# Reordering one slot's GpSimd additions, gates and a weight's low half in a four-layer block network

**Trace summary.** The page is one execution under the profiler, slowest core; times in us unless marked ns, Lnnn a source line. Parts: engine busy times, 40 slices in busy tenths (PEclk is TensorE's granted clock), DMA queues, the critical chain, the costliest instruction groups (busy, mean ns, idle before and its releaser), DMA issues. The chain is left out here.

```text
span 2364.2 us, 34451 instructions
## 1 busy us (share of the span) xinstructions
PE 2339.5 (99%) x11146; PEld 1953.5 (83%) x11146; DVE 1614.0 (68%) x2938; ACT 1332.9 (56%) x2319; POOL 1516.3 (64%) x1637
## 2 busy tenths in 40 slices
PE   9999999999999999999999999999999999999998
PEld 7888888888888888878888888888888888888886
DVE  3677777777777777878887756665566756574545
ACT  5666766676667666656555544444444444444443
POOL 3476876677667867768888845555555556455544
PEclk9999999999999999999999999999999999999999
DMA  7244454445444453246767656463465454454342
GB/s 258 50 99 107 102 140 112 102 103 139 112 107 107 109 125 103 86 139 205 257 206 221 219 188 215 159 188 144 176 188 179 164 180 154 164 195 168 141 158 76
DMA packets 410545, 357.24 MB, mean 151 GB/s; under 512 B 284944, under 2 KB 373264, under 8 KB 394000
## 3 DMA queue, kind: packets, MB, share of 16 engines
q1 hardware_dynamic: 409408, 354.44, 49.1%
q10 hardware_dynamic: 976, 0.81, 0.1%
HBM read 250.99 MB, written 104.20 MB: 150 GB/s over the span
## 5 line engine op out<-in xcount | busy, mean ns | idle before, releaser
L887 POOL TENSOR_TENSOR hid_lo<-full,hid_hi 128x512 fp32r<-128x512 f32 x384 | 505.6, 1331 | 500.4 <-ACT full L1165 459.2
L1664 DVE SCALAR_TENSOR_TENSOR full<-ps,bias_cols,sum 128x512 f32<-128x512 f32 x384 | 288.1, 750 | 199.6 <-PE ps L1965 182.0
L1963 PE MATMUL ps<-hid_hi,m_w 128*128 128x512 f32 x1024 | 399.5, 390 | 0.1
L1965 PE MATMUL ps<-hid_hi,m_w 128*128 128x512 f32 x1024 | 398.5, 389 | 0.0
L1964 PE MATMUL ps<-hid_lo,m_w 128*128 128x512 f32 x1024 | 398.4, 389 | 0.0
L1162 ACT ACTIVATE hid_hi<-ps,bias_cols 128x512 fp32r<-128x512 f32 x128 | 88.3, 690 | 507.0 <-PE ps L1965 507.0
L1963 PE MATMUL ps<-te_hi,m_w 128*128 128x512 f32 x896 | 351.1, 392 | 3.0 <-DVE sum L1655 1.1
L1965 PE MATMUL ps<-te_hi,m_w 128*128 128x512 f32 x896 | 348.8, 389 | 0.0
L1964 PE MATMUL ps<-te_lo,m_w 128*128 128x512 f32 x896 | 348.6, 389 | 0.0
L1963 PEld LDWEIGHTS ps<-hid_hi,m_w 128*128 128x128 f32 x1024 | 192.2, 188 | 40.5 <-issue 0.5
L1965 PEld LDWEIGHTS ps<-hid_hi,m_w 128*128 128x128 f32 x1024 | 192.2, 188 | 40.4
(11 more groups left out here) (211 smaller groups left out, 5636.1 us busy)
## 6 DMA issues: line engine op xcount, KB each, us to landing
m_w<-prepared SPq DMA_DIRECT2D x96, 1408.0 KB, 6.1
prepared<-m_w SPq DMA_DIRECT2D x32, 1408.0 KB, 5.8
h_store<-h_out SPq DMA_DIRECT2D x32, 512.0 KB, 3.8
we_raw<-in_W SPq DMA_DIRECT2D x64, 256.0 KB, 6.4
gate_bc<-gate_rows SPq DMA_DIRECT2D x64, 256.0 KB, 6.4
z<-z_store SPq DMA_DIRECT2D x30, 512.0 KB, 3.9
hT_store<-turned_h SPq DMA_DIRECT2D x96, 128.0 KB, 3.2
h_in<-h_store SPq DMA_DIRECT2D x24, 512.0 KB, 5.4
```

Of the source, the lines that this page charges most:

```text
L887: nc.gpsimd.tensor_tensor(out=hid_lo[:, k, :], in0=full[:, k, :], in1=f32(hid_hi[:, k, :]), op=ALU.subtract).then_inc(hid_ready, 1)
L1664: nc.vector.scalar_tensor_tensor(out=full[:, k, :], in0=src, scalar=b1_col(e, 2 * fp + BLOCK_ROW[k]), in1=other[:, :], op0=ALU.add, op1=AL ...
L1963: nc.tensor.matmul(out, w[0], x[0], start=first, stop=False, skip_group_check=True)
L1965: return nc.tensor.matmul(out, w[1], x[0], start=False, stop=last, skip_group_check=True)
```

**Old kernel.**

| | before |
|---|---|
| time, median of 3 runs | 2366.42 us |
| time of the profiled execution | 2365.91 us |
| its span | 2364.2 us |
| TensorE (PE) busy | 2339.5 us, 99% |
| VectorE (DVE) busy | 1614.0 us, 68% |
| ScalarE (ACT) busy | 1332.9 us, 56% |
| GpSimd (POOL) busy | 1516.3 us, 64% |
| mean granted TensorE clock | 0.996 |

**Task.**

```python
def block(h, p):
    r = _retention(h, wk)
    m = r @ w1 + b1
    a, gate = jnp.split(m, 2, axis=-1)
    m = a * jax.nn.silu(gate) @ w2 + b2
    m = _groupnorm1(m, gg, gb)
    y = m + h
    f = jax.nn.gelu(y @ wf1 + bf1_, approximate=False) @ wf2 + bf2_
    return (_layernorm(f + y, lg, lb), None)
...
out, _ = jax.lax.scan(block, x, params)
```

**Modification.** In slot A's part of a step, GpSimd now adds the halves of h before it makes slot B's low halves of f, where it did so after them; the additions are made in four pieces of 256 columns, in both slots, instead of two of 512. ScalarE makes both gates before both high halves of u, and VectorE both products before the first low half of u. At seams the high half of Wf1 moves ahead of slot A's gates on ScalarE, and its low half moves from GpSimd (four pieces of 256 columns) to VectorE (one instruction of 1,024 columns), ahead of slot A's products.

```diff
             def whole_hT(s, at):
...
                 for c in range(DC):
-                    nc.gpsimd.tensor_tensor(out=y[s][:, c, :], in0=f32(hT_sp[s][0][:, c, :]), in1=f32(hT_sp[s][1][:, c, :]),
-                                            op=ALU.add).then_inc(g_rstd[s], GN_ADD // DC)
+                    for part in (slice(0, S // 2), slice(S // 2, S)):
+                        ins = nc.gpsimd.tensor_tensor(out=y[s][:, c, part], in0=f32(hT_sp[s][0][:, c, part]),
+                                                      in1=f32(hT_sp[s][1][:, c, part]), op=ALU.add)
+                    ins.then_inc(g_rstd[s], GN_ADD // DC)
@@ GpSimd, body
                         layernorm_gain(pool, nc.gpsimd, B_, earlier, z[B_][:, :, :], BLOCKS)
+                    whole_hT(A_, now)
                     split_f(B_, before)
-                    whole_hT(A_, now)
                     layernorm_rstd(A_, before)
...
-                if seam:
-                    split_weight("f1", now.layer)
                 rstd_group(A_, now)
                 if seam:
+                    pool.wait_ge(w_lo, split_count("f1", now.layer))
                     split_weight("f2", now.layer)
@@ ScalarE, body
                     high_f(B_, before, FC - 1)
+                    if seam:
+                        next_high_weight("f1", now.layer, f1_psum[B_], before)
...
-                gate(A_, now, 0)
-                high_u(A_, now, 0)
-                gate(A_, now, 1)
-                high_u(A_, now, 1)
+                for c in range(DC):
+                    gate(A_, now, c)
+                for c in range(DC):
+                    high_u(A_, now, c)
...
-                if seam:
-                    next_high_weight("f1", now.layer, f1_psum[B_], before)
@@ VectorE
+            def low_weight(name, follows, l):
+                dve.wait_ge(w_hi, high_count(name, l))
+                dve.wait_ge(w_lo, split_count(follows, l))
+                nc.vector.tensor_tensor(out=wide(1, name), in0=raw[:, SPANS[name]], in1=f32(wide(0, name)),
+                                        op=ALU.subtract).then_inc(w_lo, 1)
@@ VectorE, body
+                if seam:
+                    low_weight("f1", "m2", now.layer)
                 gated(A_, now, 0)
+                gated(A_, now, 1)
                 low_u(A_, now, 0)
-                gated(A_, now, 1)
                 if before:
                     residual(B_, before, 0)
                 low_u(A_, now, 1)
```

**Estimate beforehand.** The prediction took TensorE, 99% busy, to bound the kernel. Seam stalls of +7 us, plain-step stalls of +3.5 us and -8 us for removed waits gave +2.5 us: 2368.8 us, between 2364.5 and 2373.5.

**After the run.**

| | before | after |
|---|---|---|
| time, median of 6 runs each | 2367.11 us | 2384.52 us |
| span of the profiled execution | 2364.2 us | 2383.4 us |
| GpSimd busy | 1516.3 us | 1533.2 us |
| TensorE busy | 2339.5 us | 2348.1 us |

The account below looks back on a forecast made before the run.

Parts of the forecast that it names:

- where and why TensorE would stall: At slot B's low halves of f: additions of at least 2.54 us exceed GpSimd's 0.56 us seam slack and 1.63 us pause.
- the two waits that the change aimed at: TensorE's waits for slot A's low halves of u, 3.3 us, and the seams' group norm sums, 3.1 us, both go.
- a stall of 0.1 to 0.5 us in a plain step: TensorE at the low halves of f, which end near 472.0 us for a matmul at 471.89; some twelve steps, about 3.5 us.
- 2.9 us for the additions: GpSimd's additions of h: at least 2.54 us, probably 2.9 us in four pieces.
- its way to the slower side: VectorE's hT subtractions hold up GpSimd's additions in plain steps: twelve stalls of 0.7 us or more, about 2374 us; no chance given.
- a stall of 2.0 to 2.5 us at a seam: TensorE at the low halves of f, behind the additions, as GpSimd has 0.56 us slack; three times, some 7 us.
- hidden behind the stall: At seams, VectorE's low half of Wf1 delays u by one to two us, at no extra cost beside TensorE's stall.
- some restart cost: Addition to the 6.4 us won from TensorE's two waits, for u and the group norm's sums, making perhaps 8 us.

**Why the prediction was wrong.**

**The cause.** The kernel became 17.4 us slower because GpSimd's additions of h now stand ahead of the low halves of f, for which TensorE waits: its waits for them rose from 0.8 to 16.3 us as the profile counts them, and by the starts of the same matmuls 25.5 us were lost there and 8.6 us given back elsewhere. Shown both ways: with this order alone undone the changed kernel took 2362.01 us, 22.5 us less; with this order alone put into the kernel before, that took 2376.44 us, 9.6 us more. The two differ because other parts of the change cost time only in the new order: with additions of 512 columns again the changed kernel took 4.6 us less, and with the halves of Wf1 made as before 3.1 us less. 9.6, 4.6 and 3.1 us add up to 17.3 us, which leaves next to nothing for the order of gates and products, the one part that no run undid alone (the sum is as uncertain as its terms, whose intervals reach up to 4 us to either side).

**Right: where and why TensorE would stall.** The prediction said that GpSimd had a slack of 0.56 us at a seam and a pause of 1.63 us in a plain step, and that additions of 2.5 to 2.9 us placed ahead would use these up. All of the loss is at that place.

**Right: the two waits that the change aimed at go away, worth up to 8 us.** The wait for slot A's low halves of u went from 3.3 to 0.8 us and that for the group norm's sums from 3.1 to 0.4 us, and 8.6 us came back by the starts of the matmuls. The reason given, both gates first together with the additions moved, asked for more than was needed: with the order alone changed the two waits fell to 0.8 us and nothing, with gates and Wf1 untouched, and with the order alone undone they stayed at 1.1 and 0.6 us. Either part of the change removes most of them.

**Wrong, the term that failed first: a stall of 0.1 to 0.5 us in a plain step, 3.5 us in all.** It measured 1.04 to 1.07 us in each of nine plain steps and 2.52 and 1.99 us in the last two, 14.0 us together. I took 2.9 us for the additions, as if they ran alone. They moved from beside VectorE's low halves of u, where a step had room for both, to beside VectorE's subtractions for hT, and took 3.73 us there, while the two subtractions took 2.06 us instead of 1.49. With those subtractions cut to 64 columns, and nothing else changed, the additions took 2.84 us and the plain step lost 0.14 to 0.20 us, inside the predicted 0.1 to 0.5; the kernel took 2371.13 us, 13.4 us less, of which the steps without a seam hold about 10 us. So the subtraction of times was sound and the price of the additions was not. In the last two steps the low halves of f themselves already took 6.04 us before the change instead of 5.05, so their slack was smaller; the prediction read one plain step and multiplied it by twelve:

```profile
898.41 6.04 POOL L804 TENSOR_TENSOR pf_sp<-tmp,pf_sp 128x512 fp32r<-128x512 f32 x4 [1.62 <-ACT pf_sp L1083]
```

The prediction did name this meeting, as its way to the slower side with about 2374 us, and left it out of its sum. The trace of before could have decided it: at the second seam, where GpSimd's gain of z ran into the same subtractions, the gain took 3.74 us instead of 2.83 us in a plain step, and the subtractions 2.02 us:

```profile
523.83 3.74 POOL L450 TENSOR_TENSOR z<-z,lnv 128x256 f32<-128x256 f32 x4
...
524.95 2.02 DVE L1335 TENSOR_TENSOR hT_sp<-hT_in,hT_sp 128x512 fp32r<-128x512 f32 x2
```

The Trainium skill, page "SBUF — State Buffer", section "SBUF: two separate sides", says that GpSimd and a VectorE instruction with two SBUF inputs contend for one shared port pair when GpSimd reads SBUF as well, that the one which starts first holds it to the end of its instruction, and that the other waits in full. The traces agree as far as they go. VectorE's subtraction with both inputs in SBUF (hT, 512 columns) spans 646 to 1789 ns in the kernel after, and the one with an input in PSUM spans 673 to 693 ns:

```profile
L1336 DVE TENSOR_TENSOR hT_sp<-hT_in,hT_sp x64: 646/904/1789, 5.3 to 976.0; 128x512 fp32r<-128x512 f32 x64
...
L1336 DVE TENSOR_TENSOR ry_sp<-ps,ry_sp x64: 673/681/693, 36.7 to 1015.2; 128x512 fp32r<-128x512 f32 x64
```

(The view is that of one tile: minimum, median and maximum in ns, then the first and last start.) And where the subtraction for hT has only 64 columns it still waits for a whole GpSimd instruction:

```profile
466.65 0.74 POOL L840 TENSOR_TENSOR y<-hT_sp,hT_sp 128x256 f32<-128x256 f32 x1
466.70 0.77 DVE L1336 TENSOR_TENSOR hT_sp<-hT_in,hT_sp 128x64 fp32r<-128x64 f32 x1
```

The addition that started first is not lengthened, and the subtraction, an eighth of its former size, ends 0.08 us after it; so it went in each of the fifteen steps of that run in which slot B finishes a layer (at the seams behind the gain of z). This is one engine waiting for the other, not both running at a lower rate. That the shared thing is a port, no run here shows.

**Wrong: a stall of 2.0 to 2.5 us at a seam, some 7 us in all.** It measured 3.82 to 3.85 us for each, 11.5 us. The additions took 2.85 us and the slack was 0.56 us, as predicted; what was missing is that the low halves of f behind them took 6.43 us instead of 5.04. One us of this comes from the part that the prediction called hidden behind the stall: VectorE's low half of Wf1, one instruction of 1.92 us, ran beside them. With Wf1 given back to GpSimd they took 5.46 us, and the kernel 2381.47 us, 3.1 us less. The prediction asked what this instruction did to VectorE's own chain, and not what it did to GpSimd. The other 0.4 us stayed with Wf1 given back; VectorE's first low half of u then ran beside the last low half of f, which it did not before, but no run shows that this is the reason.

**Left out: what a wait costs beyond the arrival of its data.** In a plain step the profile shows 0.46 us of idle TensorE in two waits, and the matmuls of that group came 1.06 us later. The end of a matmul is modelled, so the first 0.16 us of a gap or so, the difference between a duration of 0.39 us and a distance of 0.23 us, does not count as idle, and the matmul after a wait is followed at 0.34 us instead of 0.23. For the loss the prediction took the time by which GpSimd would end too late; the matmul started 0.05 us after that end, and with the 0.11 us behind it each step lost about 0.16 us more. With this and the measured durations the sums come out: at a seam 2.85 - 0.56 + 1.39 + 0.16 = 3.84 us. For the gain the prediction had such a cost ("some restart cost"), and not for the loss.

**The smaller pieces.** The prediction took 2.9 us for four additions and 2.54 us for two. With 512 columns in one instruction the changed kernel took 2379.90 us, 4.6 us less, or about 0.3 us for each of fourteen steps, so this difference was about right.

**What to carry to other kernels.**

When two calls of a helper engine are exchanged, the slack of what is pushed back has to be read step by step, and the moved call has to be costed beside its new neighbours on the other engines: here GpSimd's additions went from a place where they cost nothing to one where they took 3.73 instead of 2.84 us and TensorE waited for what stood behind them. A change of several parts is worth splitting before it is kept: the same change without its reordering was 4.9 us faster than before, with it 17.4 us slower.

**What was not expected of the hardware.**

A wait on TensorE costs more than its idle time in the profile. These are the rows of the second seam after the change:

```profile
541.61 0.50 PE L1972 MATMUL ps<-pf_sp,w_plain 128*128 128x512 f32 x1 [1.18 <-POOL pf_sp L804]
541.95 0.40 PE L1973 MATMUL ps<-pf_sp,w_plain 128*128 128x512 f32 x1
542.18 0.40 PE L1974 MATMUL ps<-pf_sp,w_plain 128*128 128x512 f32 x1
```

The matmul ahead of them started at 540.04, so the distance was 1.57 us where it is otherwise 0.23; together with the 0.34 us to the next one the wait cost 1.45 us, and 1.18 us are shown as idle. A short wait of 0.19 us cost 0.46 us in the same way (477.88 to 478.46 to 478.80 in the plain step after). The granted clock stayed at 1.00 in these stretches, so no change of clock stands behind it.
